# A longer memset between two gathers on GpSimd, and more of the gathered columns made by TensorE

## The edit

It changes the size of the memset from 32 to 288 words in all four loops, and the split of the columns: TensorE makes 7.8, 6.4, 7.8 and 4.8 columns per chunk in place of 7.2, 6, 7.2 and 4, so that 300 of the 9450 indirect DMAs of the loops become TensorE columns (9150 are left). The numbers of one-hot buffers and PSUM banks follow from the new counts of columns.

```diff
-PE_COLS = ((7, 7, 7, 7, 8), (6,) * RING, (7, 7, 7, 7, 8), (4,) * RING)
+PE_COLS = ((8, 8, 8, 7, 8), (7, 6, 6, 6, 7), (8, 8, 8, 7, 8), (5, 5, 5, 4, 5))
-BIT_BUFS = (3, 3, 4, 4)
-LOOK = (3, 3, 4, 4)
-TILE_BUFS = (3, 2, 4, 2)
-TILE_BANKS = ((4, 5, 7), (4, 5), (2, 3, 4, 5), (4, 5))
+BIT_BUFS = (3, 4, 3, 4)
+LOOK = (3, 4, 3, 4)
+TILE_BUFS = (3, 2, 3, 2)
+TILE_BANKS = ((4, 5, 7), (4, 5), (2, 3, 4), (4, 5))
-PAUSE = 32
+PAUSE = (288, 288, 288, 288)
-        one_hots = [sb(f"one_hot{b}", [P, H1, P], F32R) for b in range(max(TILE_BUFS))]
+        one_hots = [sb(f"one_hot{b}", [P, H1, P], F32R) for b in range(max(LOOK))]
-        pause = mz_m[:, 0:PAUSE]
+        pause = [mz_m[:, 0:words] for words in PAUSE]
-                            nc.gpsimd.memset(pause, 0.0).then_inc(paused, 1)
+                            nc.gpsimd.memset(pause[l], 0.0).then_inc(paused, 1)
```

## The computation

```python
h = jnp.maximum(_layernorm(x, axis=-1), 0.0)
x = x + _L0_gnn_ref(h, edge_attr_32, src, dst)      # rel[src] * pattern, mean over dst
h = jnp.maximum(_layernorm(x, axis=-1), 0.0)
x = x + _L1_gnn_ref(h, edge_index, Wq, Wk, Wv, Wo)  # softmax attention over the edges of dst
h = jnp.maximum(_layernorm(x, axis=-1), 0.0)
x = x + _L2_gnn_ref(h, W, src, dst)                 # sum of X[src], then @ W
h = jnp.maximum(_layernorm(x, axis=-1), 0.0)
x = x + _L3_gnn_ref(h, edge_index, edge_weight1, edge_attr_3, edge_attr_5, W)  # 9-term tensor product
```

## Where the time went without the edit

| what | value |
|---|---|
| time, median of 3 | 13445.19 us |
| the profiled execution: its time, its span | 13444.65 us, 13442.7 us |
| GpSimd busy | 10945.7 us (81%), 19396 instructions |
| TensorE busy (matmul) | 11935.2 us (89%) |
| VectorE busy | 10045.9 us (75%) |
| ScalarE busy | 3410.1 us (25%) |
| indirect DMAs of L449 | 9450, mean 967 ns |
| mean granted clock of TensorE | 0.953 |

### Its profile

How to read it: one execution, slowest core, us unless ns; L and a number is a source line. 1 busy time by engine, 2 the same in 40 slices (tenths; PEclk the granted TensorE clock), 3 DMA queues, 4 the chain that set the end, 5 groups by cost and what they waited for, 6 DMA issues and landing times.

```text
span 13442.7 us, 218928 instructions
## 1 busy us (share of the span) xinstructions
PE 11935.2 (89%) x54963; PEld 9725.1 (72%) x54963; DVE 10045.9 (75%) x13610; ACT 3410.1 (25%) x3808; POOL 10945.7 (81%) x19396
## 2 busy tenths in 40 slices
PE   7999999994799999999589999999679999999995
PEld 6888888883577777777478888888656666666663
DVE  8888888886799999999866666666566766666665
ACT  2222222221233333333222222222211111111110
POOL 6888888887888888888578888888878888888885
PEclk9999999996899999999899999999889999999997
DMA  5455545552444444444354545454333333333331
GB/s 178 149 163 164 159 146 163 164 157 66 115 133 132 133 133 133 131 134 133 83 130 132 134 132 135 131 135 131 103 77 82 83 86 82 83 81 83 82 82 48
DMA packets 1246763, 1612.16 MB, mean 120 GB/s; under 512 B 464660, under 2 KB 1064568, under 8 KB 1245720
## 3 DMA queue, kind: packets, MB, share of 16 engines
q10 hardware_dynamic: 586448, 1044.46, 23.8%
q1 hardware_dynamic: 341512, 397.07, 10.9%
q0 software_dynamic: 318144, 165.10, 8.4%
HBM read 1051.24 MB, written 554.30 MB: 119 GB/s over the span
## 4 chain that ended last, share of the span: by engine, by line
issue 28%; PE 25%; POOL 25%; DVE 18%; ACT 2%; POOLq 1%; DVEq 0%; DMA 0%; ACTq 0%; SPq 0%
POOL rows L449 16%; PE psum L621 12%; PE psum L703 10%; POOL work L454 5%; PE psum L694 3%; DVE tile_rows L836 2%; POOL outs L463 2%; DVE psum L1088 2%; DVE psum L1069 2%; DVE work L1085 2%; DVE rows L843 2%; DVE mx L1077 1%; DVE psum L1055 1%; DVE outs L1099 1%; DVE outs L1091 1%
## 5 line engine op out<-in xcount | busy, mean ns | idle before, releaser
L449 POOL DMA_INDIRECT rows<-h_table,idx x9450 | 9141.9, 967 | 2069.6 <-POOL work L454 1647.7
L621 PE MATMUL psum<-h_parts,one_hot 128*128 128x448 f32 x43036 | 9292.7, 375 | 285.7 <-ACT one_hot L500 200.3
L621 PEld LDWEIGHTS psum<-h_parts,one_hot 128*128 128x128 f32 x43036 | 8157.6, 191 | 1191.9 <-DVE tile_rows L836 213.5
L500 ACT ACTIVATE one_hot<-keys 128x896 fp32r<-128x896 bf16 x2178 | 2002.2, 948 | 5351.2 <-PE psum L621 2629.1
L836 DVE TENSOR_TENSOR tile_rows<-psum,h_mask 128x448 f32<-128x448 f32 x3074 | 1908.6, 621 | 1306.3 <-PE psum L621 1007.0
L843 DVE TENSOR_REDUCE rows<-tile_rows 128x32 f32<-128x448 f32 x3074 | 1895.9, 617 | 74.4
L703 PE MATMUL psum<-work,bd_t 128*128 128x512 f32 (+1 forms) x4500 | 1726.0, 511 | 86.5 <-DVE work L1208 85.8
L1208 DVE TENSOR_TENSOR work<-psum,work 128x800 f32<-128x800 f32 x1125 | 1102.2, 989 | 462.7 <-PE psum L694 413.8
L703 PEld LDWEIGHTS psum<-work,bd_t 128*128 128x128 f32 x4500 | 816.2, 192 | 768.2 <-issue 577.4
L454 POOL MEMSET work<- 128x32 f32 x9450 | 1362.9, 144 | 3.5
L493 ACT ACTIVATE one_hot<-bit_hot 128x896 fp32r<-128x896 bf16 x607 | 578.6, 953 | 1536.0 <-DVE bit_hot L815 1524.3
(11 more groups left out here) (178 smaller groups left out, 6005.3 us busy)
## 6 DMA issues: line engine op xcount, KB each, us to landing
keys<-hots ACTq DMA_DIRECT2D x2186, 224.0 KB
keep_in<-keep_flat SPq DMA_DIRECT2D x2000, 100.0 KB
rows<-h_table,idx POOLq DMA_INDIRECT x9450
sums<-outs ACTq DMA_DIRECT2D x375, 400.0 KB
hots<-bit_hot ACTq DMA_DIRECT2D x607, 224.0 KB
attn<-outs ACTq DMA_DIRECT2D x125, 800.0 KB
hots<-work ACTq DMA_DIRECT2D x303, 224.0 KB
edge_in<-pattern_c SPq DMA_DIRECT2D x125, 400.0 KB
```

Of the source, the lines that this page charges most:

```text
L449: nc.gpsimd.indirect_dma_start(out=rows[:, r, j * D:(j + 1) * D], out_offset=None, in_=h_table[:, :], in_offset=bass.IndirectOffsetOnAxis( ...
L500: nc.scalar.activation(one_hots[i % LOOK[l]][:, :, :], loaded_hots[i % BIT_BUFS[l]], ACT.Copy).then_inc(one_hot_cast, 1)
L621: last = nc.tensor.matmul(banks[TILE_BANKS[l][b]][:, 0:H0 * D], one_hots[hot][:, h1, :], h_parts[:, part, h1 * H0 * D:(h1 + 1) * H0 * D], ...
```

## Expected

The prediction took GpSimd's stream of gathers and memsets to bound the loops: 9150 periods of 1.47 us, 13,440 us, plus 1,580 us for the rest give about 15,020 us, with a range of 14,350 to 15,550 us.

## Timing with the edit

New time over old: 1.1136, so slower.

The changed kernel takes 14964.76 us (median; 14959.9 to 14971.27), beside 13436.65 us for the kernel before, run on the same chip: 1.1136 times as long, with a 95% interval of 1.1124 to 1.1148. It is 1528 us slower.

A forecast was written before the change was run, and what follows sets the result against it.

The forecast's parts named there:

- GpSimd sets the pace of the loops: All four loops: gathers follow each other without waiting for another engine; 9150 periods of 1.47 us make 13,440 us.
- The price of a word: GpSimd's memset between gathers: 0.84 ns a word, so 256 more words add about 0.215 us to each period.
- The other 1,580 us stay as they are: Ends of chunks, turns of the loops and node stages between layers: 1,580 us, left unchanged.
- TensorE's 300 columns more cost nothing beyond this: TensorE in the loops: 900 us more work fits; layer 3's chunk about 29 us, below GpSimd's over 30.
- The 2.4 us for the 0.8 columns more: Layer 3 on TensorE: 0.8 columns more per chunk make its chunk some 2.4 us longer, about 29 us.
- The strongest way to the other side: Between gathers: a 0.3 us gap swallows the longer memset; about 13,380 us, half hidden near 14,200; chance of faster 0.06.
- 300 gathers taken away return 377 us: GpSimd's loops: 300 fewer gathers give back 377 us of the 1,967 us that the longer memsets cost.
- The forecast's own way to a faster kernel: Gap swallows memset: layers 0 to 2 gain some 250 us, layer 3 loses up to 200; 13,380 us, faster 0.06.

## Afterwards

### Why the forecast held, and which of its steps did not

The main cause is the longer memset. It grew from 144 to 356 ns, it stands in order between two gathers on the engine that paces the loops, and the distance from one gather to the next grew from 1.255 to 1.47 us. With the longer memset alone the kernel took 15399.0 us, 14.4% more than before; with the new split of the columns as well 14964.76 us, 11.4% more. The split gives back about 3%, because each of its 300 columns takes a period of 1.47 us off GpSimd. In the changed kernel GpSimd's gathers waited for something other than a memset at 101 places only, nearly all of them at the ends of turns and the starts of layers, so no other engine held them up within a loop.

**GpSimd sets the pace of the loops; 9150 periods of 1.47 us and 1,580 us for the rest make 15,020 us.** The period came out as forecast, 1.47 us, and the time within 55 us (14,964.76). The price of a word behind it, 0.84 ns, was right (0.83 measured) by a lucky choice of base. It set the 144 ns of the 32 words against 118 ns for a single element, but that was the one memset of a uint8 element; the float32 ones of the same trace were shorter:

```profile
L1390 POOL MEMSET const-float32-1.0<- 128x1 f32 x1 | 0.1, 104 | 0.0
L1390 POOL MEMSET const-float32-0.0<- 128x1 f32 x1 | 0.1, 98 | 0.3 <-issue 0.3
```

From these the same working gives 1.3 to 1.5 ns a word and 16,080 us or more, outside the forecast's range. The memsets of 32, 160 and 288 words (144, 249 and 356 ns) lie on a line of 0.83 ns a word that starts at about 117 ns, where the uint8 memset happened to be. The Trainium skill, page "GPSIMD Engine Reference", section "1. Specifications", gives GpSimd's clock as 1.2 GHz. One word a cycle would by it be 0.83 ns, an estimate, and the trace agrees: 212 ns for 256 words.

**The other 1,580 us stay as they are.** This step failed in its parts, and its errors nearly cancelled. In layer 0 the time of a chunk (25 columns, 17 or 18 of them gathered) grew by 4.05 us where the periods account for 2.94. Most of the difference is gathers that became longer there, above all those beside one pair of VectorE instructions: by the busy time of layer 0's loop they took 1017 ns on average before (2227.54 us for 2190) and 1079 ns after (2281.09 us for 2115), where 950 is usual. Above the usual that is 17.2 x 0.129 less 17.8 x 0.067 = 1.03 us per chunk, some 130 us in all. GpSimd's stops at the ends of turns grew there as well, from 79.2 to 108.6 us. In layers 1 and 3 the chunk grew by 0.8 us less than the periods, some 100 us each. These two layers had not been paced by GpSimd alone: with no memset between the gathers they kept their length within 2 us (3131.2 to 3131.6, and 3404.1 to 3405.7), while layers 0 and 2 lost 107 and 99 us. From its first gather to its last GpSimd needed 3071.0 and 3384.6 us in them, 24.6 and 27.1 us per chunk, where the loops took 25.25 and 27.68. The first part of the longer memset fell into that slack.

**TensorE's 300 columns more cost nothing beyond this.** In the time that held, but in layer 3 with next to nothing to spare. The forecast gave layer 3's chunk 29 us on TensorE's side, a full us below GpSimd's 30. With the new split and the memset back at 32 words the chunk took 30.14 us, at 160 words 30.15, at 288 words 30.19. So TensorE's side was mis-sized by about 1.1 us, and in the changed kernel layer 3 is as full on TensorE's side as on GpSimd's; the columns alone make its loop 303 us longer, the long memset adds 7 to that. The 2.4 us for the 0.8 columns more were right, the base was not: a chunk of layer 3 had been 27.68 us long already, with TensorE busy nearly all of it, and 27.68 + 2.4 is 30.1. With the old columns and the long memset the loop was longer still (3869.4 us against 3713.7), so in the whole change the columns do pay, even there.

**The strongest way to the other side: a gap of 0.3 us stands between gathers anyway and may swallow the longer memset.** The gap is real. Without any memset the gathers still began every 1.25 us, with 0.30 us between, so the 32 words cost no more than 0.005 us of the period. But it holds no more than they fill: the next gather begins 0.17 us after the memset's end, at 32, 160 and 288 words alike (memsets of 144, 249 and 356 ns), and each word above 32 was paid for. So the memset of 32 words had been at about the size that hides; sizes between 32 and 160 words were not run.

**300 gathers taken away return 377 us.** They returned about 410 us beside the long memset: 1.1441 less 1.1136, times 13,437, some 30 us either way. Beside the short one they returned nothing: the new split alone made the kernel 3.2% slower (13882.55 against 13455.13 us), as layers 1 and 3 were already held by something other than GpSimd and grew by 170 and 303 us. The forecast's own way to a faster kernel, a period that stays at 1.255 us, would have come to the same: some 13,880 us and not 13,380.

### What to carry to other kernels

A longer instruction on the engine that paces a loop costs its growth times its count, but only above what hides in a gap that stands beside it anyway; two places in the trace, one with and one without the instruction, show that gap. Whether moving work to a second engine pays depends on which engine paces each stage: the same 300 columns cost 3.2% with GpSimd's short period and returned about 3% with its long one. The length of each loop in several variants, read from the first and last start of one instruction that comes once in every chunk, shows which stages are bound by what, where busy shares leave it open: a loop that keeps its length while an engine's work is changed was not that engine's.

### What the runs showed of the hardware that was not expected

**A memset of 32 words after each gather costs next to nothing in the period, but 3 us at the end of each turn of a loop.** With it, GpSimd stops for some 2.9 us at 98 places (282.7 us in all), and for up to 0.93 us at some places inside the turns. With a semaphore increment in its place no gap between two gathers of layers 0 and 2 was longer than 0.32 us. The kernel was 1.6% faster (0.9839, interval 0.9823 to 0.9856), and 206 of its 216 us lie in these two loops, which GpSimd paced. That GpSimd's sequencer gets ahead of its gathers only where it need not wait for a memset between them would explain it. The run took away the memset and the wait for its end together, and neither was tried by itself.

**Gathers get longer under some VectorE instructions.** In layer 0 of the changed kernel one gather took 2.59 us where 0.95 is the rule; it began 0.06 us after VectorE's pair of comparisons L919, each with two operands in SBUF:

```profile
2018.13 3.17 DVE L919 TENSOR_TENSOR work<-work,iota 128x3200 bf16<-128x3200 int16 x2
2018.19 2.59 POOL L449 DMA_INDIRECT rows<-h_table,idx  x1 [0.16 <-POOL work L454]
2021.30 1.01 POOL L449 DMA_INDIRECT rows<-h_table,idx  x1 [0.17 <-POOL work L454]
```

The Trainium skill, page "SBUF — State Buffer", section "Who interferes with whom", says that a VectorE instruction with two SBUF inputs contends with a GpSimd instruction that reads SBUF. The lengthened gather, which takes its indices from SBUF, agrees with that. So does the whole of layer 0. In the changed kernel 263 of its 2150 gathers overlap such a comparison and took 1680 ns on average, 99 of them about 2590; the others took 993. In the kernel before 373 of 2225 overlapped one and took 1187 ns, the others 984. Above 950 ns apiece the overlapping ones cost 192 us after and 88 before, which is most of what layer 0's gathers grew by. No run here took L919 away, so it is read from the traces and not shown by an experiment.

**TensorE's granted clock fell where GpSimd was slowest.** It was 0.953 before, 0.943 after, and 0.900 with the long memset alone, where TensorE waits most. The same 54963 matmuls then kept it busy 12590.8 us in place of 11935.2. GpSimd set that kernel's pace, so no part of its time was seen to hang on this.
